# A graph network on one core: the attention's flags made in convolution two, chain steps moved up one place, tables loaded ahead, 32-bit one-hots

### What is the reference?

```python
h = relu(layernorm(x)); x = x + gcn2(h)      # two edge-weighted convolutions, 1/sqrt(degree) norms
h = relu(layernorm(x)); x = x + attention(h) # typed projections, softmax over a node's incoming edges
h = relu(layernorm(x)); x = x + conv(h)      # unweighted convolution
h = relu(layernorm(x)); x = x + diffusion(h)
# diffusion: 8 heads
e = sum(fh[src] * ft[dst] * attn_p) / D * log(in_deg)[dst]
tag = exp(e - segment_max(e, dst)[dst]) * sigmoid(gh[src] + gt[dst])
a = tag / segment_sum(tag, dst)[dst]
for _ in range(5):
    f = 0.85 * segment_sum(f[src] * a, dst) + 0.15 * feat0
# then a residual, a layernorm and a feed-forward layer
```

### What does the change do?

Six things are done. (1) The flags are computed on VectorE in convolution two, ahead of its loop of adds, and stored at that stage's end; the projection makes none. (2) The flags are repeated for the heads in convolution three by two small DMAs in each turn, in place of two large ones at its start. (3) In the softmax chain, two products with an accumulated output stand for a product and a reduction, and most later steps move one place up in the order of VectorE's instructions; the product of the exponential with the gate stands after the score's reduction, and the product of the gathered rows with the windows stands ahead of the scaling of rows. (4) In the gated attention the score rows are copied ahead of the sigmoid. (5) Two tiny activations there bring the exponential's table right after the sigmoid and the sigmoid's at the end of a turn. (6) In the degrees stage GpSimd writes its one-hots as 32-bit values, and TensorE reads their upper halves.

```diff
+        if flags == "make":
...
+            open_, kept = env.SC[:, 0:n_flags], env.den[:, 0:n_flags]
...
+        if flags == "repeat":
+            repeated = sem("repeated")
+
+            @block.scalar
+            def _(act):
+                def body(turn, last):
+                    hold(act, env, summed, turn * RING + RING)
+                    for kind in range(2):
+                        act.dma_start(
+                            env.headflags[kind, bass.ds(turn * TURN * HEADS, TURN * HEADS), :].rearrange(
+                                "(t h) w -> t h w", h=HEADS),
+                            env.rowflags[kind, bass.ds(turn * TURN, TURN), :].unsqueeze(1).to_broadcast(
+                                [TURN, HEADS, FLAGW])).then_inc(repeated, 16)
+                turns(act, TURNS, body)
+                act.wait_ge(repeated, TURNS * 32)
+
...
+                if flags == "make":
+                    sp.dma_start(sides[:, :, :], env.ins["dst_sides"]).then_inc(sides_loaded, 16)
+                    sp.dma_start(ends, env.ins["dst_ends"].unsqueeze(0)).then_inc(sides_loaded, 16)
...
                 turns(sp, TURNS, body)
+                if flags == "make":
+                    for kind, made, rows_, tiles in ((1, kept_made, kept, tile_kept), (0, open_made, open_, tile_open)):
+                        sp.wait_ge(made, 1)
+                        sp.dma_start(env.rowflags[kind].rearrange("(b p) w -> p b w", p=P),
+                                     rows_.rearrange("p (b w) -> p b w", b=RB)).then_inc(flags_stored, 16)
+                        sp.dma_start(env.tileflags[kind:kind + 1, :, :],
+                                     tiles.rearrange("p (j t) -> p j t", j=3)).then_inc(flags_stored, 16)
+                    sp.wait_ge(flags_stored, 64)
...
                                 bass.IndirectOffsetOnAxis(ap=idx[:, k, u:u + 1], axis=0)).then_inc(fetched[k], 16)
                 turns(pool, TURNS, body)
-
-        if beside:
-            @block.scalar
-            def _(act):
-                for kind in range(2):
-                    act.dma_start(env.headflags[kind].rearrange("(t h) w -> t h w", h=HEADS),
-                                  env.rowflags[kind, 0:NT, :].unsqueeze(1).to_broadcast([NT, HEADS, FLAGW])
-                                  ).then_inc(env.flags_repeated, 16)
-                act.wait_ge(env.flags_repeated, 32)
...
+        def make_flags(dve):
...
+            V.memset(kept_rows[:, :, 0:1], 0.0)
+            V.memset(kept_rows[:, :, P:P + 1], 0.0)
+            V.memset(cont, 0.0)
+            V.tensor_tensor(kept_rows[:, :, 1:P], d[:, :, 1:P], d[:, :, 0:P - 1], ALU.is_equal)
+            V.tensor_tensor(first, d[:, :, :], d[:, :, 0:1].to_broadcast([P, RB, P]), ALU.is_equal)
+            V.tensor_tensor(last, d[:, :, :], d[:, :, P - 1:P].to_broadcast([P, RB, P]), ALU.is_equal)
+            dve.wait_ge(sides_loaded, 32)
+            V.tensor_copy(endsf, ends)
+            link(V.tensor_copy(sidesf[:, :, :], sides[:, :, :]))
+            V.tensor_tensor(met[:, :, 0:1], sidesf[:, :, 0:1], d[:, :, 0:1], ALU.is_equal)
+            V.tensor_tensor(cont[:, 1:NTR], endsf[:, 0, 1:NTR], endsf[:, 1, 0:NTR - 1], ALU.is_equal)
+            V.tensor_tensor(single, endsf[:, 0, :], endsf[:, 1, :], ALU.is_equal)
+            link(V.tensor_tensor(met[:, :, 1:2], sidesf[:, :, 1:2], d[:, :, P - 1:P], ALU.is_equal))
+            V.tensor_tensor(first, first, met[:, :, 0:1].to_broadcast([P, RB, P]), ALU.mult)
+            V.tensor_tensor(last, last, met[:, :, 1:2].to_broadcast([P, RB, P]), ALU.mult)
+            V.tensor_tensor(tile_kept[:, 0:NTR], single, cont[:, 0:NTR], ALU.mult)
+            link(V.tensor_tensor(tile_kept[:, NTR:2 * NTR], single, cont[:, 1:NTR + 1], ALU.mult))
+            link(V.tensor_copy(single, cont[:, 0:NTR]))
+            dve.sem_inc(kept_made, 1)
+            V.tensor_scalar(open_, kept, -1.0, BIG, ALU.add, ALU.mult)
+            V.tensor_scalar(tile_open, tile_kept, -1.0, BIG, ALU.add, ALU.mult).then_inc(open_made, 1)
...
+            if flags == "make":
+                make_flags(dve)
...
                             ins = nc.tensor.matmul(flip[:, u, :], lhsT=upper, rhs=ident_b[:, :], start=True, stop=True)
                         ins.then_inc(flipped, 1)
                     if k == 0 and is_chunk(c):
...
@@ -644,9 +713,10 @@
                         copy_weights(T - 2)
                     if k == 0 and is_chunk(c):
                         act.wait_ge(rows_turned, c + 1)
+                        nc.scalar.copy(score_row[:, :], score_rows).then_inc(rows_copied, 1)
                         if gated:
                             nc.scalar.activation(opened[:, :], gate_rows, ACT.Sigmoid).then_inc(opened_ready, 1)
-                        nc.scalar.copy(score_row[:, :], score_rows).then_inc(rows_copied, 1)
+                            nc.scalar.activation(warmed[:, 0:1], env.ident[0:1, 0:1], ACT.Exp)
                     if k == 2 and is_chunk(c):
                         act.wait_ge(fall_made, c + 2)
...
+                    if gated and k == 3 and is_chunk(T):
+                        nc.scalar.activation(warmed[:, 1:2], env.ident[0:1, 0:1], ACT.Sigmoid)
             every_turn(act, body)
...
-                        dve.wait_ge(weights_copied, T - 1)
-                        scale_rows(a, third, k)
                     if is_group(g):
                         dve.wait_ge(wanted, g + 1)
                         dve.wait_ge(gathered[slot(third, k)], lap * 16 * GT + 16 * GT)
                         head_rows = rows[:, slot(third, k), :, 0:F]
                         V.tensor_tensor(head_rows, head_rows, want[:, k % 2, :, 0:F], ALU.mult).then_inc(multiplied, 1)
+                    if gated and is_group(a):
+                        dve.wait_ge(weights_copied, T - 1)
+                        scale_rows(a, third, k)
...
                     if here and k == 1:
                         dve.wait_ge(runs_spread, c * 2 + 1)
-                        linked(V.tensor_tensor(back_mine[:, :, :], back, own, ALU.mult))
+                        for side in range(2):
+                            ins = V.scalar_tensor_tensor(out=back_mine[:, side, :], in0=back[:, side, :], scalar=1.0,
+                                                         in1=of_tile[:, :], op0=ALU.mult, op1=ALU.mult,
+                                                         accum_out=carried[:, side:side + 1])
+                        linked(ins)
...
-                        dve.wait_ge(exped, c + 1)
-                        dve.wait_ge(sum_loaded, c * 32 + 32)
-                        if gated:
-                            dve.wait_ge(opened_ready, c + 1)
-                            linked(V.tensor_tensor(ex[:, :], ex[:, :], opened[:, :], ALU.mult))
                     if here and k == 3:
                         dve.wait_ge(runs_spread, c * 2 + 2)
-                        linked(V.tensor_tensor(back_mine[:, :, :], back, own, ALU.mult))
+                        for side in range(2):
+                            ins = V.scalar_tensor_tensor(out=back_mine[:, side, :], in0=back[:, side, :], scalar=1.0,
+                                                         in1=of_tile[:, :], op0=ALU.mult, op1=ALU.mult,
+                                                         accum_out=carried[:, side:side + 1])
+                        linked(ins)
...
                     if here and k == 1:
                         after_link()
-                        linked(V.tensor_reduce(carried[:, :], back_mine[:, :, :], AX.X, ALU.add))
+                        linked(V.scalar_tensor_tensor(out=top[:, :], in0=max_flags[:, P + 1:2 * P + 1],
+                                                      scalar=carried[:, 0:1], in1=top[:, :], op0=ALU.add, op1=ALU.max))
                     if here and k == 2:
+                        dve.wait_ge(exped, c + 1)
+                        dve.wait_ge(sum_loaded, c * 32 + 32)
+                        if gated:
+                            dve.wait_ge(opened_ready, c + 1)
+                            linked(V.tensor_tensor(ex[:, :], ex[:, :], opened[:, :], ALU.mult))
...
                     if here and k == 3:
                         after_link()
-                        linked(V.tensor_reduce(carried[:, :], back_mine[:, :, :], AX.X, ALU.add))
+                        linked(V.scalar_tensor_tensor(out=total[:, :], in0=sum_flags[:, P + 1:2 * P + 1],
+                                                      scalar=carried[:, 0:1], in1=total[:, :], op0=ALU.mult, op1=ALU.add))
...
                     if here and k == 1:
                         after_link()
-                        linked(V.scalar_tensor_tensor(out=top[:, :], in0=max_flags[:, P + 1:2 * P + 1],
-                                                      scalar=carried[:, 0:1], in1=top[:, :], op0=ALU.add, op1=ALU.max))
+                        linked(V.scalar_tensor_tensor(out=top[:, :], in0=max_flags[:, 2 * P + 1:3 * P + 1],
```

(106 more changed lines are left out.)

41 lines of the change are left out of this document (removed).

### What did one profiled run look like?

How to read it: one execution, slowest core, us unless ns; L and a number is a source line. 1 busy time by engine, 2 the same in 40 slices (tenths; PEclk the granted TensorE clock), 3 DMA queues, 4 the chain that set the end, 5 groups by cost and what they waited for, 6 DMA issues and landing times. The chain is left out here.

```text
span 11000.1 us, 143666 instructions
## 1 busy us (share of the span) xinstructions
PE 5242.0 (48%) x24370; PEld 4408.2 (40%) x24370; DVE 5464.8 (50%) x16435; ACT 2442.1 (22%) x6679; POOL 7362.6 (67%) x7801
## 2 busy tenths in 40 slices
PE   1344434448677734443677744443444344434445
PEld 1333333334566623332566643333333333333333
DVE  6333333344677733334688864444444444444444
ACT  4222222223677710002565520000000000000002
POOL 6777677760677737772677747776777677767772
PEclk9999955559677755555777755555555555555556
DMA  1222222214555552221666632222222222222221
GB/s 38 54 53 53 55 53 53 53 43 183 171 159 158 154 111 53 53 53 46 163 170 169 169 93 53 53 53 57 53 53 53 57 53 53 53 57 53 53 53 37
DMA packets 929429, 880.41 MB, mean 80 GB/s; under 512 B 430854, under 2 KB 773488, under 8 KB 922770
## 3 DMA queue, kind: packets, MB, share of 16 engines
q0 software_dynamic: 266240, 603.67, 20.7%
q1 hardware_dynamic: 649460, 252.82, 9.0%
q10 hardware_dynamic: 13344, 20.50, 0.9%
HBM read 779.39 MB, written 117.36 MB: 82 GB/s over the span
## 5 line engine op out<-in xcount | busy, mean ns | idle before, releaser
L355 PE MATMUL sums<-onehot,rows 128*128 128x128 f32 x11648 | 3016.9, 441 | 4390.3 <-DVE rows L370 2492.4
L355 PEld LDWEIGHTS sums<-onehot,rows 128*128 128x128 f32 x11648 | 2593.1, 328 | 4814.7 <-DVE rows L370 2680.7
L289 POOL DMA_INDIRECT rows<-Ftab,idx x3328 | 3146.9, 946 | 1059.5 <-issue 1003.5
L289 POOL DMA_INDIRECT rows<-Htab,idx x2496 | 2360.4, 946 | 892.9 <-issue 643.2
L398 DVE TENSOR_TENSOR acc<-acc,sums 128x128 f32 x5824 | 1672.9, 287 | 2426.8 <-PE sums L355 1847.7
L370 DVE TENSOR_TENSOR rows<-rows,W 128x512 f32<-128x512 f32 x832 | 575.9, 692 | 1878.8 <-DMA rows<-Ftab,idx 1878.8
L552 POOL DMA_INDIRECT big<-Ktab,idx x832 | 792.6, 953 | 567.7 <-DMA idx<-kidx_groups 315.9
L552 POOL DMA_INDIRECT big<-FTtab,idx x832 | 815.7, 980 | 470.2 <-issue 237.6
L84 DVE TENSOR_TENSOR onehot<-iota_near,dloc 128x512 f32<-128x512 f32 x1456 | 993.9, 683 | 0.2
L316 ACT ACTIVATE rows<-rows,eweight 128x128 f32<-128x128 f32 x1664 | 531.2, 389 | 1567.1 <-DMA rows<-Htab,idx 1567.1
L1315 ACT COPY staged<-acc 128x512 f32 (+1 forms) x28 | 17.3, 618 | 3282.6 <-PEq L1353 3224.3
(11 more groups left out here) (252 smaller groups left out, 5044.0 us busy)
## 6 DMA issues: line engine op xcount, KB each, us to landing
win<-Dtab SPq DMA_DIRECT2D x832, 68.0 KB
win<-Qtab SPq DMA_DIRECT2D x832, 64.0 KB
rows<-Ftab,idx POOLq DMA_INDIRECT x3328
Ktab<-kv SPq DMA_DIRECT2D x49, 1024.0 KB
rows<-Htab,idx POOLq DMA_INDIRECT x2496
idx<-in_src_groups SPq DMA_DIRECT2D x1664, 2.0 KB
headflags<-rowflags ACTq DMA_DIRECT2D x2, 10010.0 KB, 94.5
big<-Ktab,idx POOLq DMA_INDIRECT x832
```

The lines of the kernel that those rows point to most:

```text
L289: nc.gpsimd.indirect_dma_start(rows[:, k, u, :], None, table, bass.IndirectOffsetOnAxis(ap=idx[:, k, u:u + 1], axis=0)).then_inc(fetched[k ...
L355: ins = nc.tensor.matmul(sums[:, k % BANKS, u, :], lhsT=rows[:, k, u, :], rhs=onehot[:, k, u, :], start=True, stop=True)
```

### How fast was the old version?

| | |
|---|---|
| median of three runs | 10997.34 us (10993.81 to 10997.35) |
| profiled execution | 11001.91 us, span 11000.1 us |
| busy, share of the span | PE 48%, PEld 40%, DVE 50%, ACT 22%, POOL 67% |
| gathers of the edge stages | 7488, about 950 ns each |
| gated attention | from about 5293 us to 6440 us |
| plain attention | from about 2800 us to 3870 us |
| flag making on DVE in the projection | about 17 us, between 2517 us and 2545 us |
| copy of the flags for the heads | two DMAs of 10010 KB, 94.5 us to landing |

### What did the forecast say?

GpSimd's gather queue was taken to set the pace in nearly every stage, 1.25 us a gather. Terms: 50 + 5 + 20 + 12 + 10 - 3 = 94 us, so 10903; shaded to 10910 us, range 10860 to 10965.

### What happened to the run time?

The edit saved 0.79% of the run time.

The changed kernel takes 10910.82 us, median of four runs (10906.02 to 10912.85), against 10997.35 us before, median of four: a ratio of 0.9921, 95% interval 0.9904 to 0.9938. The time saved is 86.5 us. The profiled executions span 10911.0 us and 11000.1 us, 89.1 us apart.

The account below looks back on a forecast made before the run.

Parts of the forecast that it names:

- The gated attention, forecast 50 us: Gated attention: early exponential table, later reader and head product in the weights' wait return half of the excess, 50 us.
- an excess of 100 us: Gated attention: 832 gathers at 1.37 us each, 0.12 us over the undisturbed 1.25 us, 100 us in all.
- the head product fills the wait for the weights: Gated attention: the head product fills VectorE's idle wait for the weights, 17.9 us; counted within the 50 us.
- Convolution three, forecast 20 us: Convolution three: one large flag copy slows the opening, 33.9 us of index-load waits; spread over turns it returns 20 us.
- The fear that copies spread over 52 turns would add 1 us in each: Convolution three: spread flag copies queue ahead of gathers' packets; part of the 11030 us case, slower given 0.04.
- The degrees stage, forecast 12 us for 32-bit one-hots: Degrees stage: if 32-bit output is quicker, TensorE waits less for GpSimd's one-hots of 878 ns; 12 us counted.
- half of the 26 us: Degrees stage: about 0.5 us a turn over 52 turns, 26 us, if 32-bit output is quicker; 12 us was counted.
- The projection, forecast 10 us: Attention's projection: flags leave it, where they delay the first blocks; 10 us back.
- Convolution two, forecast 3 us of cost: Convolution two: 17 us of VectorE flag work is hidden by the gathers' ring but for about 3 us.
- The plain attention, forecast 5 us: Plain attention: already near the floor, it gives 5 us.

Follow-up runs that it names:

- the kernel that ran beside it: Changed kernel with only the flags' copy for the heads put back as two large DMAs at convolution three's start; 10935.39 us, gated gathers 1085.9 us.

### Why was the prediction right in its sum and wrong in several terms?

The forecast was 10910 us, 94 us of gain shaded to 87; measured were 10910.82 us and 86.5 us. That the two agree within 1 us is luck: the terms were off both ways and cancelled. Two stages made the gain, the gated attention with 40.0 us and convolution three with 33.7 us, and the projection added 16.0 us. The main cause is that VectorE no longer waits for ScalarE's exponential in the gated attention: with that wait put back, 36.5 of the 40.0 us were gone.

- **The gated attention, forecast 50 us, measured 40.0 us and 3.7 us in the stretch behind it.** The mechanism named, hiding VectorE's wait for the exponential, is the main cause of this gain, the largest of the kernel. With the product of exponential and gate read early again and the tables loaded on demand the stage's gathers took 1120.4 us against 1083.9 us: 36.5 us. The later place of the reader is worth 24.8 us of it (1095.6 us with it and without the early tables), the tables loaded ahead 11.7 us, each to within the 2 us by which the same stage differed between two sets of runs. The chain steps one place up are worth 11 us alone (1113.7 us against 1124.9 us with the whole softmax as before). The size came from an excess of 100 us, read in one stretch of 400 us, of which half was taken. Over the whole stage the excess was 85 us, and only 56.6 us of it were waits of GpSimd; 28.4 us were gathers that took longer than elsewhere, which this change could not return. It removed 43.2 us of the waits.
- **The head product ahead of the scaling, forecast as a gain, is a loss.** With the scaling alone put back first the stage fell to 1077.1 us, 6.8 us less (8.8 us against the kernel that ran beside it). The step that failed is "the head product fills the wait for the weights": it did (17.9 us in 400 us became 9.6 us), and VectorE waited later instead, for the score rows (8.1 us became 18.7 us). I had counted a wait as saved without asking what VectorE meets next. The loss beyond that came from a side that the prediction left out: with the head product first the gathers on GpSimd took 10.7 us more in all, while GpSimd's waits hardly differed (13.5 us and 15.4 us).
- **A wait put back is not its size in time.** The wait for the exponential came back with 0.8 us a turn when the tables were loaded on demand, and cost 0.2 us a turn, since other waits and the gathers became shorter. The steps put back one on the other, 11.2 us for the chain steps, 6.7 us lost by the two orders, 24.8 us for the later reader and 11.7 us for the tables, add up to 41.0 us because each is measured from the one before; in another order they could come out otherwise.
- **Convolution three, forecast 20 us, measured 33.7 us.** The cause was right, the size was not. It was read from 33.9 us of waits for index loads, of which 27.4 us stood ahead of the first gather and were no cost of the copy; the price is in gathers not issued. With the two large copies of 10010 KB put back alone, 26 gathers fewer were issued in 183 us, 32.5 us at 1.25 us each, and the stage took 1069.8 us against 1037.2 us. During the burst 10.6 to 11.8 us passed from an index load's issue to the gather that waits for it, against 2.5 us in a quiet queue; many of these pauses bear the name "issue" in the profile. The Trainium skill says in "DMA: Bandwidth & Descriptors", section on queues, rings and completion order, that each DMA engine goes round the queues that have work, packet by packet. That would let a small index load stand among a burst's packets; the 11 us agree with it in direction, while the share of each queue was not measured.
- **The fear that copies spread over 52 turns would add 1 us in each** did not come true: convolution three took 1038.8 us, as fast as the stages with no copy.
- **The degrees stage, forecast 12 us for 32-bit one-hots, gave nothing.** 208 one-hots take 186.3 us in 32 bits and took 186.85 us in 16. The output's format isn't what costs. I named this as open and still gave it half of the 26 us; the 3.3 us that the first gather came earlier is nearly all from loads in unchanged code.
- **The projection, forecast 10 us, measured 16.0 us.** The blocks that waited for VectorE's flags returned 7.4 us, less than forecast. The other 8.6 us came from the end of the stage, where the kernel before stored the flags behind its last key table and waited for them; the forecast had no term for these stores.
- **Convolution two, forecast 3 us of cost, measured 5.9 us, and by another mechanism.** I expected VectorE to be late for its adds. GpSimd waited for nothing there; its gathers became 6.0 us longer in all while VectorE made the flags, as told below.
- **The plain attention, forecast 5 us, gave nothing.** It took 1056.7 us after 1054.1 us, and 1055.8 us with its function as before. Of the 15 us above the undisturbed pace 9.2 us were waits, and after the change 12.1 us: the moved steps did not shorten them.

### What carries over to other kernels?

Where one engine's waits reach the engine that sets the pace, move the reader of a slow answer behind work that doesn't need it, and then look at what the engine waits for next: only waits that don't return at the next meeting point are won. Cut a large copy into pieces spread over the stage when small loads feed the critical engine; the same bytes cost 33 us in one burst and nothing measurable in 104 pieces. And split a stage's time by its pacing engine into its instructions' own lengths, the pauses between them and its waits: what is in the lengths no hiding of waits brings back, and a wait for a load that the profile names shows only part of the load's price.

### What did the runs show of the hardware?

GpSimd's gathers take 0.94 to 0.95 us each in the convolutions and the hops, but not while VectorE makes the flags at the start of convolution two. The timeline of GpSimd there, changed kernel:

```profile
1377.31 2.92 POOL L328 DMA_INDIRECT rows<-Htab,idx  x1 [16.44 <-issue]
1380.53 1.68 POOL L328 DMA_INDIRECT rows<-Htab,idx  x1 [0.30 <-issue]
1382.52 0.94 POOL L328 DMA_INDIRECT rows<-Htab,idx  x1 [0.30 <-issue]
1383.76 1.69 POOL L328 DMA_INDIRECT rows<-Htab,idx  x1 [0.30 <-issue]
1385.76 1.70 POOL L328 DMA_INDIRECT rows<-Htab,idx  x1 [0.30 <-issue]
1387.77 2.82 POOL L328 DMA_INDIRECT rows<-Htab,idx  x1 [0.31 <-issue]
1390.89 0.94 POOL L328 DMA_INDIRECT rows<-Htab,idx  x1 [0.30 <-PE sums L385]
```

VectorE's flag instructions run from 1375.1 to 1390.5 us, and with their end the gathers are back at 0.94 us. The excess of the five long ones over 0.94 us is 1.98 + 0.74 + 0.75 + 0.76 + 1.88 = 6.1 us, which is the 5.9 us that the stage lost. Most of these VectorE instructions read two tensors in SBUF; the last two, beside the gather of 2.82 us, add and multiply one tensor and pass 2695 columns in 1.56 us, where those with two tensors take 1.07 us for 896. The Trainium skill says in "GPSIMD Engine Reference", Key points, that GpSimd shares its SBUF interfaces with VectorE and contends with VectorE instructions that have two SBUF inputs or run in a 2-port mode. This trace agrees in time and size, but not for each instruction: the gather of 0.94 us at 1382.52 us ran beside a product of two such tensors (1382.50 to 1383.63 us). No run changed the kind of VectorE's instructions to prove it.

Two other stages show lengths that depend on what VectorE does. In the gated attention of the changed kernel 129 of the 832 gathers took over 1 us, up to 1.57 us, with a median of 0.949 us; in all they took 31.6 us more than the gathers of an undisturbed stage. In the degrees stage the one-hots on GpSimd, equal but for the data, took 597 to 2254 ns. In the changed kernel the 142 that mostly ran beside VectorE's one-hots took 1020 ns on average, the 49 beside its adds of TensorE's sums 604 ns; the three longest, 2097 to 2254 ns, ran beside VectorE's copies of 32-bit weights into 16 bits. With 16-bit output it was the same: 135 of 1045 ns and 49 of 603 ns. The one-hots' time there is set by VectorE's work beside them and not by their format, as far as the overlap shows it.

Each of the 111 table loads of ScalarE in the changed kernel took 1.28 us. 107 began within 0.05 us of the end of the instruction before, and after 106 the next began within 0.05 us, as in this one:

```profile
5571.03 1.28 ACT L750 ACT_TABLE_LOAD   x1
5572.33 0.20 ACT L750 ACTIVATE warmed<-ident 1x1 f32<-1x1 f32 x1
```

The Trainium skill gives in "ScalarE: Activation LUTs", section on what ACT_TABLE_LOAD costs, about 1283 ns for the load and about 1380 ns of drain beside it. The load agrees; of a drain this trace shows nothing, neither behind the load (0.02 us) nor ahead of it, where the copy before ended at 5571.02 us, and the measurement decides: a switch costs 1.28 us here.
